# Last layer: three transforms in a row, four widenings in a row, and each bank of a transform copied by an engine of its own

## Time and profile before

| what | value |
|---|---|
| measured time | 16447.11 us |
| profiled execution, its own time | 16435.79 us |
| its span | 16433.2 us |
| TensorE busy | 14761.1 us, 90% |
| VectorE busy | 11756.3 us, 72% |
| ScalarE busy | 8705.5 us, 53% |
| mean granted TensorE clock | 0.979 of full speed |

### The profile page before, as it was taken

One profiled execution on the slowest core, in us unless ns is written; L12 is line 12 of the kernel. 1 busy time (PEld: TensorE's weight loads), 2 busy tenths in 40 slices (PEclk: granted clock), 3 DMA queues, 4 the chain that ended last, 5 costly groups with the idle time before them and its releaser, 6 DMA issues.

```text
span 16433.2 us, 765019 instructions
## 1 busy us (share of the span) xinstructions
PE 14761.1 (90%) x346258; PEld 9084.1 (55%) x346258; DVE 11756.3 (72%) x12554; ACT 8705.5 (53%) x10416; POOL 143.8 (1%) x155
## 2 busy tenths in 40 slices
PE   9889799989997899998998898999989899899988
PEld 9855455534443555555555555555555555555555
DVE  5578455556666677777777777777777777777777
ACT  1111111169997555555565555555555555555555
POOL 0011000000000000000000000000000000000000
PEclk9899899999998999999999999999999999999999
DMA  6599677767775111111111111111111111111111
GB/s 209 182 314 364 156 173 175 171 134 157 155 154 128 30 42 41 39 42 38 41 39 42 38 42 38 42 38 42 38 42 39 41 38 42 40 41 42 38 42 36
DMA packets 1566913, 1457.12 MB, mean 89 GB/s; under 512 B 639076, under 2 KB 1509044, under 8 KB 1553588
## 3 DMA queue, kind: packets, MB, share of 16 engines
q1 hardware_dynamic: 1528628, 1269.99, 32.0%
q0 software_dynamic: 35072, 138.42, 2.4%
HBM read 867.04 MB, written 541.08 MB: 86 GB/s over the span
## 4 chain that ended last, share of the span: by engine, by line
PE 50%; ACT 8%; issue 8%; DVE 2%; ACTq 0%; DMA 0%; DVEq 0%; SPq 0%
PE l_ps_conv L1553 30%; PE l_ps_x L1540 9%; ACT l_grid L1715 5%; PE l_ps_y L1530 3%; PE l_ps_conv L1564 3%; PE l_ps_conv L1570 2%; PE l_ps_x L1511 2%; ACT l_spectrum L1696 1%; ACT l_gated L1745 1%; DVE l_x_res L1862 1%; DVE l_acc L1846 1%; PE l_ps_x L1530 1%; DVE l_wide L1827 0%; PE l_ps_y L1540 0%; PE l_ps_x L1522 0%
## 5 line engine op out<-in xcount | busy, mean ns | idle before, releaser
L1846 DVE SCALAR_TENSOR_TENSOR l_acc<-l_grid,l_w_dw,l_acc 128x1024 f32<-128x1024 f32 x4096 | 5231.2, 1282 | 91.7
L1553 PE MATMUL l_ps_conv<-l_grid,l_diag 32*32 32x512 f32 x147456 | 5070.7, 599 | 124.6 <-issue 66.1
L1553 PEld LDWEIGHTS l_ps_conv<-l_grid,l_diag 32*32 32x32 f32 x147456 | 2990.3, 103 | 2037.1 <-issue 998.6
L1827 DVE TENSOR_TENSOR l_wide<-l_wide,l_gain 128x1536 f32<-128x1536 f32 x1024 | 1753.7, 1753 | 835.6 <-ACT l_wide L1706 817.0
L1540 PE MATMUL l_ps_x<-l_to_pixel,l_wide 64*64 64x64 f32 x81920 | 1602.0, 222 | 727.1 <-ACT l_grid L1715 498.6
L1540 PEld LDWEIGHTS l_ps_x<-l_to_pixel,l_wide 64*64 64x64 f32 x81920 | 1414.4, 135 | 1459.4 <-issue 1449.6
L1715 ACT ACTIVATE l_grid<-l_ps_x 128x512 f32<-128x512 f32 x2560 | 1518.1, 652 | 927.6 <-PE l_ps_x L1540 921.7
L1745 ACT ACTIVATE l_gated<-l_ps_conv 128x512 f32<-128x512 f32 x1024 | 556.0, 595 | 2326.7 <-PE l_ps_conv L1553 2242.7
L1172 PE MATMUL dw_ps<-dw_padded,dw_band 64*64 64x512 f32 x14336 | 1586.9, 594 | 130.4 <-DVE dw_gate L1230 60.1
L1530 PE MATMUL l_ps_y<-l_w_in,l_spectrum 64*128 64x384 f32 x7168 | 1631.8, 529 | 26.4 <-ACT l_grid L1715 12.8
L851 PE MATMUL dil_ps<-dil_normed,dil_taps 64*32 64x512 f32 (+1 forms) x25200 | 1535.6, 596 | 112.1 <-ACT dil_normed L824 96.9
(11 more groups left out here) (134 smaller groups left out, 13902.5 us busy)
## 6 DMA issues: line engine op xcount, KB each, us to landing
fwd_x<-in_x SPq DMA_DIRECT2D x128, 1024.0 KB, 7.6
inv_x<-in_x SPq DMA_DIRECT2D x128, 1024.0 KB, 13.8
x<-inv_x POOLq DMA_DIRECT2D x128, 1024.0 KB, 9.2
dw_x<-x SPq DMA_DIRECT2D x512, 256.0 KB, 5.1
l_x_in<-x SPq DMA_DIRECT2D x512, 256.0 KB, 5.0
l_x_res<-x SPq DMA_DIRECT2D x512, 256.0 KB
out_y<-l_x_res SPq DMA_DIRECT2D x512, 256.0 KB, 3.6
x<-dw_x SPq DMA_DIRECT2D x384, 224.0 KB
```

Of the source, the lines that this page charges most:

```text
L1553: last = nc.tensor.matmul(ps_conv[jp, g, :, :], diag[gp, ct, t, :], grid[i][gp, ct, 2 * j + kh:2 * j + kh + 2, kw:kw + W], start=(t == 0), ...
L1827: last = nc.vector.tensor_tensor(wide[k][:, f, :, :], wide[k][:, f, :, :], gain[:, :].unsqueeze(1).broadcast_to([P, NJ, CIN]), ALU.mult)
L1846: nc.vector.scalar_tensor_tensor(acc[h][:, :, :], grid[i][:, PTS, h * HR + kh:h * HR + kh + HR, kw:kw + W], w_dw_s[:, PTS, t:t + 1], acc[h ...
```

```diff
--- before.py
+++ after.py
@@ -1348,6 +1348,8 @@
         wide_scaled = s.sem("wide_scaled")
         grid_done = s.sem("grid_done")
         grid_ready = s.sem("grid_ready")
+        lower_ready = s.sem("lower_ready")
+        may_copy = s.sem("may_copy")
         halo_ready = s.sem("halo_ready")
         conv_done = s.sem("conv_done")
         gelu_ready = s.sem("gelu_ready")
@@ -1508,7 +1510,7 @@
                 for k in range(2):
                     for j in range(NJ):
                         at = (k * NJ + j) * 2
-                        last = nc.tensor.matmul(ps_x[:, k, j * P:(j + 1) * P],
+                        last = nc.tensor.matmul(ps_y[:, k, j * P:(j + 1) * P],
                                                 normed[:, at:at + 2, :, :].rearrange("p a r c -> p (a r c)"),
                                                 ident[:, :], start=True, stop=True, is_transpose=True)
                 last.then_inc(turned_done, 1)
@@ -1589,28 +1591,34 @@
                     go()
                     taps(ci, 0)
                 if made:
-
                     pe.wait_ge(wide_scaled, n * 2 + 1)
                     go()
                     invert(ps_x, 0, 0)
-                    project(ps_y, 1, 0)
-                    for ct in range(1, CTS):
-                        pe.wait_ge(grid_ready, n * GRIDS + ct)
-                        go()
-                        invert(ps_x, 0, ct)
-                        pe.wait_ge(wide_ready, n * WIDES + NJ + ct)
-                        go()
-                        project(ps_y, 1, ct)
+                    invert(ps_y, 0, 1)
+                    pe.wait_ge(grid_ready, n * GRIDS + 1)
+                    pe.wait_ge(lower_ready, n * GRIDS + 1)
+                    go()
+                    invert(ps_x, 0, 2)
                 if begun:
                     pe.wait_ge(normed_ready, m + 1)
                     if made:
-                        pe.wait_ge(grid_ready, n * GRIDS + CTS)
+                        pe.wait_ge(grid_ready, n * GRIDS + 2)
+                        pe.wait_ge(lower_ready, n * GRIDS + 2)
                     go()
                     turn()
                 if made:
-                    pe.wait_ge(wide_ready, n * WIDES + NJ + CTS)
+                    pe.wait_ge(grid_ready, n * GRIDS + 3)
+                    pe.wait_ge(lower_ready, n * GRIDS + 3)
                     go()
-                    project(ps_y, 1, CTS)
+                    project(ps_x, 1, 0)
+                    if begun:
+                        pe.wait_ge(turned_ready, m + 1)
+                        go()
+                    project(ps_y, 1, 1)
+                    for j in range(2, NJ):
+                        pe.wait_ge(wide_ready, n * WIDES + NJ + j - 1)
+                        go()
+                        project(ps_y if j % 2 else ps_x, 1, j)
                 if conv:
                     pe.wait_ge(gate_ready, q * PTS + 1)
                     go()
@@ -1628,21 +1636,10 @@
                         pe.wait_ge(spectrum_ready, m + 1)
                         go()
                     invert(ps_x, 1, 1)
-                if begun:
-                    if made:
-                        pe.wait_ge(grid_ready, n * GRIDS + CTS + 1)
-                    else:
-                        pe.wait_ge(spectrum_ready, m + 1)
+                    pe.wait_ge(grid_ready, n * GRIDS + 4)
+                    pe.wait_ge(lower_ready, n * GRIDS + 4)
                     go()
-                    project(ps_y, 0, 0)
-                if made:
-                    pe.wait_ge(grid_ready, n * GRIDS + CTS + 2)
-                    go()
-                    invert(ps_x, 1, 2)
-                if begun:
-                    pe.wait_ge(wide_ready, m * WIDES + 1)
-                    go()
-                    project(ps_y, 0, 1)
+                    invert(ps_y, 1, 2)
                 if ended:
                     a = number(ended)
                     if conv:
@@ -1651,13 +1648,16 @@
                     go()
                     output(ended[2])
                 if begun:
-                    if made:
-                        pe.wait_ge(grid_ready, n * GRIDS + GRIDS)
+                    for j in range(NJ):
+                        if j >= 2:
+                            pe.wait_ge(wide_ready, m * WIDES + j - 1)
+                        elif made:
+                            pe.wait_ge(grid_ready, n * GRIDS + 5 + j)
+                            pe.wait_ge(lower_ready, n * GRIDS + 5 + j)
+                        else:
+                            pe.wait_ge(spectrum_ready, m + 1)
                         go()
-                    project(ps_x, 0, 2)
-                    pe.wait_ge(wide_ready, m * WIDES + 2)
-                    go()
-                    project(ps_y, 0, 3)
+                        project(ps_y if j % 2 else ps_x, 0, j)
 
             steps(pe, step)
 
@@ -1684,7 +1684,7 @@
                 if not (isinstance(m, int) and m == 0):
                     act.wait_ge(spectrum_done, m * SPECTRUM_TILES)
                 nc.scalar.sem_inc(may_start, 1)
-                nc.scalar.activation(turned[:, :, :, :], ps_x[:, :, :].rearrange("p k (j c) -> p k j c", j=NJ), ACT.Copy
+                nc.scalar.activation(turned[:, :, :, :], ps_y[:, :, :].rearrange("p k (j c) -> p k j c", j=NJ), ACT.Copy
                                      ).then_inc(turned_ready, 1)
 
             def spectrum_copy(strip):
@@ -1711,15 +1711,16 @@
                     act.wait_ge(chain, (n - NB + 1) * (2 * CHAIN))
                 act.wait_ge(grid_done, (n * GRIDS + k * CTS + ct + 1) * GRID_TILES)
                 nc.scalar.sem_inc(may_start, 1)
-                for p in range(2):
-                    last = nc.scalar.activation(patches(i, k, ct, p),
-                                                ps[:, p, :].rearrange("p (j r c) -> p j r c", r=PATCH, c=PATCH), ACT.Copy)
-                last.then_inc(grid_ready, 1)
+
+                nc.scalar.activation(patches(i, k, ct, 0),
+                                     ps[:, 0, :].rearrange("p (j r c) -> p j r c", r=PATCH, c=PATCH), ACT.Copy
+                                     ).then_inc(grid_ready, 1)
 
             def halo_copies(strip):
                 n, i = number(strip), strip[2]
                 before = (i - 1) % NB
                 act.wait_ge(grid_ready, (n + 1) * GRIDS)
+                act.wait_ge(lower_ready, (n + 1) * GRIDS)
                 nc.scalar.sem_inc(may_start, 1)
 
                 def rows(g, r):
@@ -1775,36 +1776,36 @@
                     normalise(begun)
                 if ended:
                     base(ended, 1)
+
+                if made:
+                    grid_copy(made, ps_x, 0, 0)
+                    grid_copy(made, ps_y, 0, 1)
+                    grid_copy(made, ps_x, 0, 2)
+                if begun:
+                    turn_copy(begun)
                 if conv:
                     gelu(conv, 0)
                 if made:
-                    for ct in range(CTS):
-                        grid_copy(made, ps_x, 0, ct)
-                        wide_copy(made, ps_y, 1, ct)
-                if begun:
-                    turn_copy(begun)
-                if made:
-                    wide_copy(made, ps_y, 1, CTS)
+                    for j in range(NJ):
+                        wide_copy(made, ps_y if j % 2 else ps_x, 1, j)
                 if ended:
                     side_gelu(ended, 0)
                     side_gelu(ended, 1)
                 if conv:
                     base(conv, 0)
-                    gelu(conv, 1)
                 if begun:
                     spectrum_copy(begun)
                 if made:
                     grid_copy(made, ps_y, 1, 0)
+                if conv:
+                    gelu(conv, 1)
+                if made:
                     grid_copy(made, ps_x, 1, 1)
-                if begun:
-                    wide_copy(begun, ps_y, 0, 0)
-                if made:
-                    grid_copy(made, ps_x, 1, 2)
+                    grid_copy(made, ps_y, 1, 2)
                     halo_copies(made)
                 if begun:
-                    wide_copy(begun, ps_y, 0, 1)
-                    wide_copy(begun, ps_x, 0, 2)
-                    wide_copy(begun, ps_y, 0, 3)
+                    for j in range(NJ):
+                        wide_copy(begun, ps_y if j % 2 else ps_x, 0, j)
 
             steps(act, step)
 
@@ -1828,6 +1829,16 @@
                                                    gain[:, :].unsqueeze(1).broadcast_to([P, NJ, CIN]), ALU.mult)
                 last.then_inc(wide_scaled, 1)
 
+            def lower_copy(strip, ps, k, ct):
+                n, i = number(strip), strip[2]
+                if k + ct == 0 and not (isinstance(n, int) and n < NB):
+                    dve.wait_ge(chain, (n - NB + 1) * (2 * CHAIN))
+                dve.wait_ge(grid_done, (n * GRIDS + k * CTS + ct + 1) * GRID_TILES)
+                nc.vector.sem_inc(may_copy, 1)
+                nc.vector.tensor_copy(patches(i, k, ct, 1),
```

(23 more changed lines are left out.)

## The result

| what | before | after |
|---|---|---|
| measured time, median of 4 | 16447.88 us | 17285.13 us (17257.02 to 17306.71) |
| ratio | | 1.0504, interval 1.0487 to 1.052 |
| span of the profiled execution | 16433.2 us | 17255.3 us |
| TensorE busy | 14761.1 us, 90% | 14922.7 us, 86% |
| VectorE busy | 11756.3 us | 12767.2 us |

The change costs 837 us, 5.0%. The last line of the table is the sum of the stretches in the trace's clock record that begin after 5900 us. The last layer's first taps begin near 5415 us in both traces, and counted from there the two sums are 116 and 858 us.

The account below looks back on a forecast made before the run. TensorE sets the last layer's pace, about 44 us a strip. Terms 0.5 + 1.0 + 2.3 + 0.3 - 2.8 give 1.3 us more, taken as 0.75 us; over 256 strips 190 us: 16640 us, range 16480 to 16800.

Parts of the forecast that it names:

- The wait for the gate: Second stretch, before the output matmuls: signal, copy, two gate multiplies and signal make TensorE wait 2.3 us a strip.
- The clock: Output matmuls of the last layer: the prediction has no term for a lower clock behind the new wait.
- The waits taken away: Between and behind the two runs of taps: four waits for transform copies go, 2.8 us a strip with refill.
- The new waits for ScalarE: Second and third widening of the first stretch, four widenings behind the output: 0.5, 1.0 and 0.3 us more a strip.
- the turned strip: First stretch: the second widening waits for this strip's copy (1.02 us), about 0.5 us more.
- The pauses in issue: Inside the transforms: some of these gaps, 93 us in all, hide behind new waits; 1.3 us becomes 0.75 us a strip.
- The strongest way to the other side: Issue pauses and the spectrum's wait shrink by 1.5 us a strip together: 16380 us; faster by over 0.2%, chance 0.1.
- the spectrum's wait: Fifth wait of TensorE for a copy: stays; only the way to a faster kernel has it shrink.

## Why the kernel became slower by 837 us and not by 190

The direction was forecast, and the new wait that it was forecast from came as named, but the size was wrong by a factor of 4.4. The forecast was a sum of 1.3 us a strip (one strip is one step of the last layer's loop), cut to 0.75 us by the assumption that pauses in TensorE's issue would hide behind the new waits. The strip grew by 3.23 us. Two steps failed: the sum put the lower clock behind the new idle time at nothing, and it took the pauses to shrink where they grew. Even the uncut 1.3 us over 256 strips would have given 16780 us, 505 us short of the measured 17285 us.

**The main cause** is that VectorE does the second gate behind its last grid copy, so that TensorE stands idle in front of the output matmuls, and that the clock falls behind this idle time. The wait is 2.38 us a strip, 600 us over 252 strips. TensorE's time at half clock, counted from 5900 us on, went from 113 to 814 us. With the gate moved ahead of the last two copies and nothing else changed, the kernel took 16656.5 us, 629 us less than the changed kernel's 17285.1 us, and the half-clock time fell to 216 us. That is three quarters of the loss.

Point by point:

- **The wait for the gate (2.3 us forecast).** Right: 2.38 us measured, made of the parts that were named. From the end of the last transform 0.20 us pass until VectorE's grid copy starts, which takes 0.69 us, the two multiplies take 1.28 us, and 0.17 us later the output starts.
- **The clock (not in the sum).** This is the main step that failed. The prediction took the output matmuls at their old length. In one strip of the changed kernel the granted clock was 0.64 while they ran, with TensorE busy for 0.09 of the 2.40 us before. Two runs hold it to the idle time. With that wait filled by five matmuls whose results are thrown away, the output matmuls went from a mean of 506 back to 383 ns and the kernel gained 217 us with more work in it (17068.2 us). With the gate delayed alone, in the old order and with the old copies, the kernel took 17394.7 us, 5.6% more than the kernel before, with 783 us at half clock. The clock is worth about 1.1 to 1.6 us a strip: the 64 output matmuls and the 16 behind them pass 1.1 us faster where the clock stays up; 701 us more at half clock lose at most 350 us of matmul time, 1.4 us a strip; and strips at the full clock are 1.77 us shorter than the mean (44.50 against 46.27 us), where in the kernel before that difference is 0.17 us. The Trainium skill, in "TensorE: Matmul & The Clock Gate", section "HAM oscillation — how this bites in real kernels", describes a clock lost in this way in a kernel whose groups of matmuls wait for DMAs and start at the lower clock every time. The trace agrees that matmuls behind a wait run at the lower level, with 134 of 177 half-clock stretches beginning at an output; here it is not every time, but 167 of 252 strips.
- **The waits taken away (four of 0.65 us, 2.8 us with their refill).** Right in what it names: the waits for grid copies fell from 2.66 us to 0.04 us a strip.
- **The new waits for ScalarE (0.5, 1.0 and 0.3 us).** Right in sum, 1.78 us against 1.8 us, and partly by luck: 0.45 us for the turned strip, then 0.77 us and not 1.0 for copies of widenings between the two runs of taps, and 0.56 us and not 0.3 behind the output.
- **The pauses in issue (forecast to hide behind the new waits, 0.55 us less).** The second step that failed, wrong in direction. Inside the transforms they rose from 0.44 to 1.70 us a strip. The cut was also larger than what it was taken from: the 93 us of pauses that it rests on lie in some 242 strips, 0.4 us each. Between the two runs of taps the risen pauses and the waits for ScalarE ate the gain: 10.42 us became 10.36 us. With the copies divided and the transforms still taking turns with widenings they were 0.59 us and the kernel took 16152.0 us; with divided copies, the gate early and the transforms in a row they were 1.99 us and it took 16656.5 us. These two also differ in the waits for widenings, so the 505 us between them is not all pauses, but the pauses belong to the row. Their times point to a cause: 518 of them in the middle of a transform end 1.22 to 1.55 us (5th to 95th percentile) after a block of 16384 bytes has landed on the DMA queue for instructions, while moments taken at random lie 0.23 to 7.06 us behind a landing. A transform of 64 matmuls and 64 weight loads passes in about 1.1 us. The Trainium skill, in "Runtime: NRT & Kernel Launch", section "Instruction fetch mechanics", has each engine's instruction memory refilled in blocks of 16 KiB, and the cost of a block boundary mostly hidden. The size agrees with the packets. That loading of instructions causes the pauses was read from the trace and wasn't tried by changing the number of instructions; if it does, the cost isn't hidden in these rows, and there the measurement decides.

The terms give, a strip, 2.38 + 1.78 - 2.62 + 1.26 us for the waits and pauses and 1.1 us for the output at the lower clock: 3.9 us. The measured 3.23 us lie lower by 0.7 us. About 0.3 us of it are pauses gone from the output matmuls (at the full clock they take 2.33 us before and 2.02 us after, and no pause over 0.15 us is left between them). Some 0.45 us come from the eight widenings of a strip: counted from the start of one matmul to the start of the next, idle time taken off, they pass in 7.01 us before and in 6.56 us after. With the gate early and the same rows they pass in 6.54 us, and in the two runs where they take turns with transforms in 7.06 and 7.09 us. That leaves less than 0.1 us open.

The strongest way to the other side, the pauses and TensorE's wait for the copy of the spectrum shrinking by 1.5 us a strip (16380 us by its own account; 1.3 - 1.5 us over 256 strips gives 16396), didn't happen: the pauses grew, and the spectrum's wait stayed (101.8 us in 220.7 strips, 91.0 us in 205.3).

What was worth having in the change is the divided copy: alone, in the old order and with both gates where they were, it made the kernel 314 us faster (16152.0 us, ratio 0.9807). The order in rows was not: with the gate early, so that the main cause is gone, the changed kernel is still 1.2% slower than the kernel before.

## What to carry to other kernels

When work is added to an engine that has slack, check what stands behind it in that engine's order: copies of 0.69 us each moved a gate onto TensorE's path. Price a new idle time of TensorE twice, once for its length and once for the clock of what runs next; a look at the granted clock stretch by stretch, or a filler in the idle time, tells which of the two is being paid. Waits between groups of very short matmuls may be covering the loading of instructions, so don't count all of them as gain when they go.

## What was not expected of the hardware

- An idle time of 2.4 us in front of the output, once a strip of 46 us, was enough to bring half-clock stretches to two thirds of the strips (167 of 252), 814 us in all from 5900 us on. Before, with no such wait, they touched 15 of 252 strips, and there were 20 stretches and 113 us. The waits of 0.65 us between its transforms didn't do it.
- Adding matmuls made the kernel faster: five widening matmuls a strip, 2.3 us long together, put into TensorE's wait for the gate, saved 217 us.
- Short matmuls in a row (222 ns mean, 64 of them in about 1.1 us) pause in mid-run 2.06 times a strip, 0.92 times before. The pauses end about 1.40 us after a 16384-byte instruction block has landed, in all six kernels' traces (medians 1.39 to 1.41 us).
